# Marks of a scatter made by ScalarE out of turned numbers, and fp32 comparisons with the adds among them

## The chip, the cores and the metric

The kernel runs on one core of a Trainium2 chip. The metric is the device time of one execution in microseconds. The kernel before takes 2736.56 us (median of 3 runs, 2733.67 to 2737.91).

## The reference

A graph of 6250 nodes with 128 features and 100,000 edges, sorted roughly by target, goes through two layers. Only the first one's core matters here:

```
h   = relu(layernorm(x))
Wh  = h @ W
score = Wh[src] @ a1 + (h[src] * cos(theta[edge_type]) + c_r) @ W_r @ a2 + Wh[dst] @ a3
e   = exp(-leaky_relu(score))                       # one number per edge
x  += elu(segment_sum(e * Wh[dst], src) / segment_sum(e, src))
x  += segment_sum(relu((layernorm-relu(x) @ weight[edge_type_8])[src] + bias), dst)
```

So the first layer needs, for every edge, the row of its target node, and sums the rows by source node.

## The kernel before, in words

The kernel has five stages. It prepares positions and a table of node rows (until some 130 us). The **scatter stage** takes the edges in order of their target, in chunks of 128 edges, and writes for each edge the row of its target to a place in DRAM (`rows_d`) that is sorted by source. The **stage of the sums** reads these rows back in order of their source, computes the edge weight and adds the weighted rows to windows of 128 nodes in SBUF. Two further stages make the messages of the second layer and sum them with gathers (from 1550 us on).

A **group of the scatter stage** is 8 chunks (`GA = 8`); there are 26 turns of 4 groups, 104 groups in all. One group goes like this.
- SyncE loads 8 x 128 edge records into `rec_a`.
- VectorE (`mark_records`, L1067 on) subtracts the start of the chunk's window (`rel_a`, L1072), so each edge has the number of its target in the window, and compares it with 0 to 127: `one_a`, a one-hot of 128 x 1024 bf16 numbers (L1074). Five more small instructions make the index of the row (`idx_a`) and copy two columns into the rows.
- TensorE turns the 8 one-hots by transposes with the identity (`turn_marks`, L1603) into PSUM bank 0.
- ScalarE copies them to SBUF, `oneT_a` (`copy_marks`, L1361).
- TensorE picks rows of the table with them, 24 matmuls (`pick_rows`; all matmuls outside of transposes have the line of the helper, L1507).
- ScalarE copies the rows from three banks to `rows_a` (`copy_rows`, L1370).
- GpSimd issues 8 indirect DMAs that scatter the rows to `rows_d` (L750). It waits for `a_idx` and for ScalarE's last copy. The rings of records, rows and indices have 4 places (`HA`), and VectorE waits for the landing of the scatter of 4 groups before (`a_sent`) ahead of L1080.

The first 44 groups or so run alone. The other 60 run **beside the sums**, from about 612 to 1306 us. In that loop, a step is one group of the sums (3 blocks of 256 edges), and every second step also has one group of the scatter. The order on each engine is written out by hand in `steps_of`:
- VectorE, step k: the adds of group k-3 from PSUM bank 7 into the windows (`add_sums`, L1187, three adds that depend on each other; the numbers of the windows are loaded into registers ahead of them), the marks of group k+2 (`one_hot`, L1151, one comparison of 128 x 768 bf16 numbers), the cap of the weights of k-1 (`cap`, L1177), the scores of k (`score`, L1162 to L1170). In even steps `mark_records` follows.
- TensorE, step k: turn the marks of k+1 (L1668), the scores of k, the weighted sums of k-2, and in even steps the pick of a scatter group, in odd ones the turn of the next one's marks.
- ScalarE, step k: in even steps first the copy of the scatter marks (L1361); then the weight of k-1 (L1433), the copy of the turned marks of k+1 (L1417), the relative numbers of k+3 (`relative`, L1408), the weighing of the marks of k-1 (`weigh`, L1425, six activations), and in odd steps the copy of the rows (L1370).

After the last scatter GpSimd itself makes the marks of the remaining 60 groups of sums (L763), six comparisons for each group.

Of the kernel before, what the change touches and what calls it, by code (L numbers as in the profile page):

```python
# [12 lines left out]
ds = bass.ds  # L13
# [83 lines left out]
def build(nc, x, src, dst, t100, t8, emb, w1, b1, w2, b2, c_r, W, W_r, a, w8, bias, out):  # L97
    with ExitStack() as ctx:
# [150 lines left out]
        rel_a = sb("rel_a", [P, 2, GA])  # L249
# [12 lines left out]
        one_b, oneT_b, one_a, oneT_a = ring_of(0, HO), ring_of(1, 2), ring_of(2, 2), ring_of(3, 2)  # L262
# [115 lines left out]
        a_one = sem("a_one")  # L378
# [431 lines left out]
        def _(dve):  # L810
# [257 lines left out]
            def mark_records(i, j):  # L1068

                p, n = j % 2, i * HA + j  # L1070
                dve.wait_ge(a_rec[j], 16 * GA * (i + 1))
                link(v.tensor_tensor(rel_a[:, p, :], rec_a[:, j, :, F_DST], tab_w["d"][:, ds(n * GA, GA)], ALU.subtract))  # L1072
                since(dve, a_turned, n - 1)
                v.tensor_tensor(one_a[:, p, :, :], iota_cb[:, :].unsqueeze(1).to_broadcast([P, GA, P]),  # L1074
                                rel_a[:, p, :].unsqueeze(2).to_broadcast([P, GA, P]), ALU.is_equal).then_inc(a_one, 1)

                link(v.scalar_tensor_tensor(q_a[:, p, :], rel_a[:, p, :], -127.0, rel_a[:, p, :], ALU.add, ALU.mult))
                link(v.tensor_scalar(m_a[:, p, :], q_a[:, p, :], 0.0, OUT, ALU.is_gt, ALU.mult))
                since(dve, a_sent[j], 16 * GA * i)
                v.tensor_copy(rows_a[:, j, :, C_SRC:ROW], rec_a[:, j, :, F_SRC:F_TYPE + 1])  # L1080
                v.tensor_tensor(idx_a[:, j, :], m_a[:, p, :], rec_a[:, j, :, F_POS], ALU.add).then_inc(a_idx, 1)

            def mark_turn(i):
                steps.turn(i, 3 * HA, 7)
                for j in range(HA):
                    mark_records(i, j)
# [4 lines left out]
            steps.turn(0, 3 * HA, 7)  # L1091
# [54 lines left out]
            def one_hot(i, k):  # L1146

                g = i * KT + k
                dve.wait_ge(b_rel, g + 1)
                since(dve, b_onew, g + 1 - HO)  # L1150
                v.tensor_tensor(one_b[:, k % HO, :, :], iota_cb[:, :].unsqueeze(1).to_broadcast([P, CB, P]),  # L1151
                                rel_b[:, k % 2, :, :].rearrange("p b q -> p (b q)").unsqueeze(2).to_broadcast([P, CB, P]),
                                ALU.is_equal).then_inc(b_one, 1)
# [25 lines left out]
            def add_sums(i, k):  # L1179

                g = i * KT + k
                w = entries(ENG.DVE, "s", 1, g * GS, GS, NW - 1)
                dve.wait_ge(b_sum, g + 1)
                since(dve, b_added, g)
                for b in range(GB):
                    here = acc[:, ds(w[b], 1), :].rearrange("p o c -> p (o c)")
                    add = v.tensor_tensor(here, here, bank[7][:, b * ACC:(b + 1) * ACC], ALU.add)  # L1187
                    if b < GB - 1:
                        link(add)
                    else:  # L1190
                        add.then_inc(b_added, 1)

            def steps_of(i, ks=range(KT), beside=True):

                records = beside and not (isinstance(i, int) and not 0 <= i < BOTH - 1)
                steps.turn(i, 4 * KT + (3 * HA if records else 0), 1 if beside else BOTH + 1)
                for k in ks:
                    for d, make in ((ADD, add_sums), (MARK, one_hot), (CAP, cap), (0, score)):
                        to, slot = i + (k + d) // KT, (k + d) % KT
                        if isinstance(i, int):  # L1200
                            due = 0 <= to * KT + slot < (BESIDE if make is one_hot else SUMS)
                        else:
                            due = beside or make is not one_hot
                        if due:
                            make(to, slot)
                    if records and k % 2 == 0:
                        mark_records(ALONE + 1 + i, k // 2)
# [99 lines left out]
        def _(act):  # L1307
# [48 lines left out]
            def copy_marks(i, j):  # L1356
# [78 lines left out]
            def steps_of(i, ks=range(KT), beside=True):  # L1435
# [67 lines left out]
        def _(pe):  # L1503
# [285 lines left out]
```

## Time and profile before

| | |
|---|---|
| time, median of 3 runs | 2736.56 us (2733.67 to 2737.91) |
| the profiled execution's own time | 2734.13 us |
| its span | 2732.3 us |
| TensorE, matmuls | 1787.6 us busy, 65% |
| VectorE | 1685.8 us, 62% |
| ScalarE | 955.0 us, 35% |
| GpSimd | 1968.3 us, 72% |
| mean granted TensorE clock | 0.803 of full speed |

The span is the time from the first to the last instruction of one profiled execution. A busy time is the union of an engine's instructions. PE is TensorE, PEld its weight load, DVE VectorE, ACT ScalarE, POOL GpSimd and SP SyncE; a q behind the name is the engine's sequencer. In a row of a timeline, several instructions of one line and engine that follow closely are merged into one (x6) and their time is from the first start to the last end, so it overlaps the next row's start.

### The profile page before, as it was taken

The page shows a single profiled execution, that of the slowest core. Times are in us where ns is not written, and L with a number is a line of the kernel's source. Part 1 is how long each engine was busy: PE and PEld are TensorE (multiplying, and loading weights), DVE is VectorE, ACT ScalarE, POOL GpSimd, SP SyncE. Part 2 cuts the span into 40 slices and gives each one's busy share as a digit, 9 for nine tenths or more (in the row PEclk, how much of TensorE's full clock was granted, in tenths as well). Part 3 has the DMA queues.
Part 4 walks back from the last instruction along what each step waited for, and adds up shares of the span by engine and source line. Part 5 has one row for each costly group of instructions (what it writes and reads, how often), then busy time and mean ns, then how long its engine had stood idle before and what let it go on. Part 6 is the DMA issues. An engine that isn't in the chain of part 4 may idle for free.

```text
span 2732.3 us, 62766 instructions
## 1 busy us (share of the span) xinstructions
PE 1787.6 (65%) x13921; PEld 1491.5 (55%) x13922; DVE 1685.8 (62%) x6702; ACT 955.0 (35%) x2685; POOL 1968.3 (72%) x2127
## 2 busy tenths in 40 slices
PE   2777654438888888888788577555555555555554
PEld 2555433327777777667677433555555555555554
DVE  6754451118777777777677675556565565565654
ACT  1622212217767777677788675000000000000000
POOL 0777777777777777777899611777777777777774
PEclk8865656559999999999999888777777777777766
DMA  3022222225444444443333345222222222222225
GB/s 88 20 57 66 52 63 53 54 68 133 115 114 116 117 117 112 112 123 104 88 107 105 91 182 212 55 55 54 55 55 54 55 54 54 55 55 54 55 54 80
DMA packets 397064, 226.26 MB, mean 83 GB/s; under 512 B 276854, under 2 KB 362896, under 8 KB 396970
## 3 DMA queue, kind: packets, MB, share of 16 engines
q1 hardware_dynamic: 344490, 119.28, 18.9%
q0 software_dynamic: 52480, 105.88, 14.1%
q8 instruction: 39, 0.64, 0.1%
q14 instruction: 55, 0.45, 0.1%
HBM read 140.75 MB, written 87.57 MB: 84 GB/s over the span
## 4 chain that ended last, share of the span: by engine, by line
PE 27%; issue 23%; DVE 19%; POOL 14%; DMA 6%; DVEq 4%; ACT 4%; SPq 2%; ACTq 0%; POOLq 0%
PE bank L1507 26%; POOL rows_d L750 12%; DMA rows_d<-area,idx_a 5%; DVE xs L1289 5%; DVE onehots L1162 4%; DVE area L1187 3%; ACT onehots L1425 3%; DVE onehots L1281 3%; DVEq L420 2%; POOL work L763 1%; DVEq L1187 1%; DVE cap_b L1177 1%; DVE sc_b L1168 1%; SPq L575 1%; PE bank L1668 1%
## 5 line engine op out<-in xcount | busy, mean ns | idle before, releaser
L750 POOL DMA_INDIRECT rows_d<-area,idx_a x832 | 917.3, 1103 | 261.8 <-issue 251.7
L801 POOL DMA_INDIRECT area<-msg_d,rec_c x808 | 763.8, 945 | 355.5 <-issue 348.2
L1507 PE MATMUL bank<-area,onehots 128*128 128x128 f32 x3232 | 574.5, 355 | 460.1 <-DVE onehots L1281 232.2
L1507 PEld LDWEIGHTS bank<-area,onehots 128*128 128x128 f32 x3232 | 545.8, 265 | 489.4 <-issue 485.3
L1507 PE MATMUL bank<-table,work 128*128 x5736 | 564.8, 229 | 35.2 <-issue 30.4
L1507 PEld LDWEIGHTS bank<-table,work 128*128 128x128 bf16 x5736 | 435.0, 99 | 160.5 <-issue 63.2
L1289 DVE TENSOR_TENSOR xs<-xs,bank 128x256 f32 x808 | 338.0, 418 | 225.7 <-PE bank L1507 109.9
L1425 ACT ACTIVATE onehots<-work,cap_b 128x128 f32<-128x128 bf16 x1080 | 334.8, 392 | 103.9 <-DVE cap_b L1177 98.6
L1507 PE MATMUL bank<-xs,onehots 128*128 128x130 f32 x2160 | 296.3, 289 | 101.0 <-DVE area L1187 100.4
L1281 DVE TENSOR_SCALAR onehots<-table,rel_c 128x256 f32<-128x256 f32 x808 | 248.5, 368 | 145.8 <-PE bank L1507 140.0
L1507 PEld LDWEIGHTS bank<-xs,onehots 128*128 128x128 f32 x2160 | 265.7, 197 | 117.1 <-issue 96.8
L1162 DVE SCALAR_TENSOR_TENSOR onehots<-iota_c,xs,bank 128x100 bf16<-128x100 f32 x1080 | 271.4, 312 | 14.8 <-PE bank L1507 13.6
L1187 DVE TENSOR_TENSOR area<-area,bank 128x130 f32 x540 | 157.0, 291 | 159.4 <-issue 92.9
L763 POOL TENSOR_SCALAR work<-iota_cb,rel_b 128x128 bf16<-128x128 bf16 x360 | 209.2, 601 | 19.7 <-issue 11.9
L1361 ACT COPY work<-bank 128x1024 bf16<-128x1024 bf16 x104 | 105.5, 1014 | 283.9 <-PE bank L1603 276.6
L1080 DVE COPY area<-rec_a 128x16 f32<-128x16 f32 x104 | 22.3, 214 | 293.2 <-DMA rows_d<-area,idx_a 290.8
L1603 PE MATMUL bank<-identb,work 128*128 128x128 bf16 x832 | 82.5, 259 | 182.6 <-DVE work L1074 175.2
L1417 ACT COPY work<-bank 128x768 bf16<-128x768 bf16 x180 | 143.7, 798 | 121.3 <-PE bank L1668 120.5
L1603 PEld LDWEIGHTS bank<-identb,work 128*128 128x128 bf16 x832 | 66.5, 117 | 192.0 <-DVE work L1074 165.2
L1370 ACT COPY area<-bank 128x387 f32<-128x387 f32 (+1 forms) x312 | 125.0, 440 | 74.6 <-PE bank L1507 52.7
L1074 DVE TENSOR_TENSOR work<-iota_cb,rel_a 128x1024 bf16<-128x1024 bf16 x104 | 127.4, 1225 | 5.4 <-DVE rel_a L1072 0.2
L1408 ACT ACTIVATE rel_b<-xs,tab_w_s 128x2 f32<-128x2 f32 x540 | 121.4, 294 | 16.5 <-DMA xs<-rows_d 16.5
(217 smaller groups left out, 1589.1 us busy)
## 6 DMA issues: line engine op xcount, KB each, us to landing
xs<-rows_d SPq DMA_DIRECT2D x540, 132.0 KB
msg_d<-area SPq DMA_DIRECT2D x49, 512.0 KB, 2.6
rec_a<-rec_d SPq DMA_DIRECT2D x832, 2.5 KB
rows_d<-area,idx_a POOLq DMA_INDIRECT x832
rec_c<-rec_d SPq DMA_DIRECT2D x808, 2.5 KB
area<-msg_d,rec_c POOLq DMA_INDIRECT x808
out_x<-xs SPq DMA_DIRECT2D x1, 3072.0 KB
xs<-in_x SPq DMA_DIRECT2D x6, 448.0 KB, 6.4
```

The costliest lines, as they stand in the source:

```text
L750: nc.gpsimd.indirect_dma_start(out=rows_d[0:E + (PARTS - 1) * TAIL, :], out_offset=bass.IndirectOffsetOnAxis(ap=idx_a[:, j, c:c + 1], axis=0),
L763: last = nc.gpsimd.tensor_scalar(one_b[:, k % HO, c, :], iota_cb[:, :], rel_b[:, k % 2, c // QB, c % QB:c % QB + 1], None, ALU.is_equal)
L801: nc.gpsimd.indirect_dma_start(out=msg_c[:, g, j, :], out_offset=None, in_=msg_d[:, :], in_offset=bass.IndirectOffsetOnAxis(ap=rec_c[:, g, ...
L1074: v.tensor_tensor(one_a[:, p, :, :], iota_cb[:, :].unsqueeze(1).to_broadcast([P, GA, P]), rel_a[:, p, :].unsqueeze(2).to_broadcast([P, GA, ...
L1162: last = v.scalar_tensor_tensor(junk_b[:, c, :], iota_c[:, 0:R], rows_b[:, k, c // QB, c % QB, C_TYPE:ROW], bank[5 + c // GB][:, (c % GB) ...
L1187: add = v.tensor_tensor(here, here, bank[7][:, b * ACC:(b + 1) * ACC], ALU.add)
L1281: last = v.tensor_scalar(one_c[:, g % (HC // 2), j, :], wide[:, :], rel_c[:, g, j:j + 1], None, ALU.is_equal)
L1289: link(v.tensor_tensor(here, here, bank[2 * g + j // 2][:, j % 2 * WIDE:(j % 2 + 1) * WIDE], ALU.add))
L1417: s.copy(oneT_b[:, k % 2, :, :].rearrange("p j e -> p (j e)"), bank[4][:, :].bitcast(BF16)[:, 0:CB * P]).then_inc(b_oneT, 1)
L1425: last = s.activation(onew_b[:, p, c, :], one_b[:, k % HO, c, :], ACT.Copy, scale=cap_b[:, p, c:c + 1])
L1507: return t_.matmul(o, l, r, start=start, stop=stop)
L1603: last = t_.transpose(bank[0][:, :].bitcast(BF16)[:, c * P:(c + 1) * P], one_a[:, j % 2, c, :], identb[:, :])
```

## The change

The one-hot of the scatter stage is no longer made by VectorE. VectorE makes the differences in bf16 and signals them. TensorE turns, for each chunk, the column of differences repeated 128 times; in PSUM each partition e then holds the differences of all 128 edges. ScalarE makes `|e - difference|` (`Abs`, with the partition's number as bias) and then `relu(1 - that)`, which is 1 where they are equal and 0 elsewhere. The first activation stands where the copy stood in an even step, the second behind the copy of the sums' turned marks.

The marks of the sums are six comparisons of 128 numbers each, with fp32 numbers 0 to 127 as input and bf16 as output, where there was one of 768 bf16 numbers. Four of them stand ahead of the three adds, one between the first and the second add, one between the second and the third.

```diff
-        rel_a = sb("rel_a", [P, 2, GA])
+        rel_a = sb("rel_a", [P, 2, GA], BF16)
...
     def mark_records(i, j):
-                link(v.tensor_tensor(rel_a[:, p, :], rec_a[:, j, :, F_DST], tab_w["d"][:, ds(n * GA, GA)], ALU.subtract))
                 since(dve, a_turned, n - 1)
-                v.tensor_tensor(one_a[:, p, :, :], iota_cb[:, :].unsqueeze(1).to_broadcast([P, GA, P]),
-                                rel_a[:, p, :].unsqueeze(2).to_broadcast([P, GA, P]), ALU.is_equal).then_inc(a_one, 1)
-
+                v.tensor_tensor(rel_a[:, p, :], rec_a[:, j, :, F_DST], tab_w["d"][:, ds(n * GA, GA)],
+                                ALU.subtract).then_inc(a_rel, 1)
+                dve.wait_ge(a_rel, n + 1)
...
-            def one_hot(i, k):
+            def await_marks(i, k):
                 g = i * KT + k
                 dve.wait_ge(b_rel, g + 1)
                 since(dve, b_onew, g + 1 - HO)
-                v.tensor_tensor(one_b[:, k % HO, :, :], iota_cb[:, :].unsqueeze(1).to_broadcast([P, CB, P]),
-                                rel_b[:, k % 2, :, :].rearrange("p b q -> p (b q)").unsqueeze(2).to_broadcast([P, CB, P]),
-                                ALU.is_equal).then_inc(b_one, 1)
+            def one_hot(i, k, blocks):
+                for c in blocks:
+                    last = v.tensor_scalar(one_b[:, k % HO, c, :], iota_c[:, :], rel_b[:, k % 2, c // QB, c % QB:c % QB + 1],
+                                           None, ALU.is_equal)
+                return last
...
+                    if marking:
+                        await_marks(*place(k, MARK))
+                        one_hot(*place(k, MARK), range(0, CB - 2))
+                    if adding:
+                        to, slot = place(k, ADD)
+                        g = to * KT + slot
+                        w = windows_of(to, slot)
+                        dve.wait_ge(b_sum, g + 1)
+                        since(dve, b_added, g)
+                        added = steps.put(add_block(w, 0))
+                    if marking:
+                        one_hot(*place(k, MARK), range(CB - 2, CB - 1))
+                    if adding:
+                        steps.after(added)
+                        added = steps.put(add_block(w, 1))
+                    if marking:
+                        one_hot(*place(k, MARK), range(CB - 1, CB)).then_inc(b_one, 1)
+                    if adding:
+                        steps.after(added)
+                        add_block(w, 2).then_inc(b_added, 1)
...
+            def distances(i, j):
+                p, n = j % 2, i * HA + j
+                act.wait_ge(a_turned, n + 1)
+                s.activation(dist_a[:, p, :, :].rearrange("p j e -> p (j e)"), bank[0][:, :].bitcast(BF16)[:, 0:GA * P],
+                             ACT.Abs, bias=iota_p[:, 0:1], scale=-1.0).then_inc(a_dist, 1)
+            def make_marks(i, j):
+                p, n = j % 2, i * HA + j
+                act.wait_ge(a_dist, n + 1)
                 since(act, a_got[BANKS_A - 1], n - 1)
-                s.copy(oneT_a[:, p, :, :].rearrange("p j e -> p (j e)"), bank[0][:, :].bitcast(BF16)[:, 0:GA * P]).then_inc(a_oneT, 1)
+                s.activation(oneT_a[:, p, :, :].rearrange("p j e -> p (j e)"), dist_a[:, p, :, :].rearrange("p j e -> p (j e)"),
+                             ACT.Relu, bias=ones[:, 0:1], scale=-1.0).then_inc(a_oneT, 1)
...
                     if k % 2 == 0 and records(k // 2) and not (isinstance(i, int) and i == 0 and k == 0):
-                        copy_marks(ALONE + i + j // HA, j % HA)
+                        distances(ALONE + i + j // HA, j % HA)
                     if valid(CAP, k):
                         weight(i + (k + CAP) // KT, (k + CAP) % KT)
                     if valid(TURN, k):
                         copy_one_hot(i + (k + TURN) // KT, (k + TURN) % KT)
+                    if k % 2 == 0 and records(k // 2) and not (isinstance(i, int) and i == 0 and k == 0):
+                        make_marks(ALONE + i + j // HA, j % HA)
...
             def turn_marks(i, j):
-                pe.wait_ge(a_one, n + 1)
-                since(pe, a_oneT, n)
+                pe.wait_ge(a_rel, n + 1)
+                since(pe, a_dist, n)
                 for c in range(GA):
-                    last = t_.transpose(bank[0][:, :].bitcast(BF16)[:, c * P:(c + 1) * P], one_a[:, j % 2, c, :], identb[:, :])
+                    last = t_.transpose(bank[0][:, :].bitcast(BF16)[:, c * P:(c + 1) * P],
+                                        rel_a[:, j % 2, c:c + 1].to_broadcast([P, P]), identb[:, :])
```

Outside the loop beside the sums, both new activations follow each other where the copy stood. `dist_a` takes the place of `one_a` in SBUF.

## Rows read from the trace of the kernel before

**Rows 1.** The page's costliest groups; busy us, mean ns, idle us before them, its releaser.
```profile
L750 POOL DMA_INDIRECT rows_d<-area,idx_a x832 | 917.3, 1103 | 261.8 <-issue 251.7
...
L1281 DVE TENSOR_SCALAR onehots<-table,rel_c 128x256 f32<-128x256 f32 x808 | 248.5, 368 | 145.8 <-PE bank L1507 140.0
```

**Rows 2.** GpSimd's groups in 130 to 612 us, then in 612 to 1306 us.
```profile
L750 POOL DMA_INDIRECT rows_d<-area,idx_a x361 | 367.0, 1017 | 118.2 <-issue 108.8 <-ACT area L1370 9.2 <-DVE idx_a L1081 0.3
...
L750 POOL DMA_INDIRECT rows_d<-area,idx_a x472 | 551.3, 1168 | 143.9 <-issue 143.3 <-ACT rel_b L1408 0.3 <-DVE idx_a L1081 0.3
```

**Rows 3.** Timeline beside the sums: start us, us taken, engine, line, [idle before].
```profile
1000.65 1.23 DVE L1074 TENSOR_TENSOR work<-iota_cb,rel_a 128x1024 bf16<-128x1024 bf16 x1
...
1000.93 1.79 POOL L750 DMA_INDIRECT rows_d<-area,idx_a  x1 [0.30 <-issue]
...
1008.86 0.95 DVE L1151 TENSOR_TENSOR work<-iota_cb,rel_b 128x768 bf16<-128x768 bf16 x1
...
1009.41 1.24 POOL L750 DMA_INDIRECT rows_d<-area,idx_a  x1 [0.31 <-issue]
...
1010.96 0.97 POOL L750 DMA_INDIRECT rows_d<-area,idx_a  x1 [0.30 <-issue]
```

**Rows 4.** Who waited for whom, 612 to 1306 us: total us, times, longest.
```profile
POOL rows_d L750 <- issue: 143.3, 470, 0.3
...
ACT onehots L1425 <- DVE cap_b L1177: 90.7, 57, 3.2
...
DVE area L1187 <- issue: 62.6, 115, 1.3
DVE area L1080 <- DMA rows_d<-area,idx_a: 25.9, 35, 2.0
```

**Rows 5.** Prices: comparisons, weight loads; issues, min/median/max ns, 267-277 us and gathers.
```profile
2.28 0.28 DVE L826 TENSOR_SCALAR ident<-iota_c,iota_p 128x128 f32<-128x128 f32 x1
2.48 0.28 DVE L827 TENSOR_SCALAR identb<-iota_c,iota_p 128x128 bf16<-128x128 f32 x1
...
313.63 0.18 PEld L1507 LDWEIGHTS bank<-area,earlier 125*125 125x125 bf16 x1 [0.46 <-DVE work L1028]
...
313.68 0.23 PEld L1507 LDWEIGHTS bank<-work,pick 113*125 113x125 f16 x1
...
L750 POOL DMA_INDIRECT rows_d<-area,idx_a x8: 971/1010/1014, 266.9 to 276.0; - x8
...
L801 POOL DMA_INDIRECT area<-msg_d,rec_c x808: 940/944/1146, 1693.5 to 2702.4; - x162
```

**Rows 6.** Timeline of TensorE's pick and of ScalarE behind it.
```profile
1010.50 3.06 PE L1507 MATMUL bank<-table,work 128*128 x24
...
1014.09 0.80 ACT L1417 COPY work<-bank 128x768 bf16<-128x768 bf16 x1 [1.68 <-PE bank L1668]
...
1017.12 1.86 ACT L1425 ACTIVATE onehots<-work,cap_b 128x128 f32<-128x128 bf16 x6 [1.66 <-DVE cap_b L1177]
...
1018.88 1.11 ACT L1370 COPY area<-bank 128x387 f32<-128x387 f32 x3
1019.88 1.02 ACT L1361 COPY work<-bank 128x1024 bf16<-128x1024 bf16 x1
1020.79 0.22 ACT L1433 ACTIVATE wg_b<-lr_b 128x6 f32<-128x6 f32 x1
1020.90 0.80 ACT L1417 COPY work<-bank 128x768 bf16<-128x768 bf16 x1
1021.58 0.69 ACT L1408 ACTIVATE rel_b<-xs,tab_w_s 128x2 f32<-128x2 f32 x3
1022.15 1.87 ACT L1425 ACTIVATE onehots<-work,cap_b 128x128 f32<-128x128 bf16 x6
```

**Rows 7.** The comparisons L1074 beside the sums, first and last; GpSimd's first own marks.
```profile
L1074 DVE TENSOR_TENSOR work<-iota_cb,rel_a x56: 1224/1224/1227, 619.7 to 1260.8; 128x1024 bf16<-128x1024 bf16 x56
...
1306.40 6.96 POOL L763 TENSOR_SCALAR work<-iota_cb,rel_b 128x128 bf16<-128x128 bf16 x12
```

More of the change, by code:

```diff
@@ L260, in ring_of @@
             return work[:, at:at + SIZES[n]].bitcast(BF16).rearrange("p (h s e) -> p h s e", h=h, e=P)
-        one_b, oneT_b, one_a, oneT_a = ring_of(0, HO), ring_of(1, 2), ring_of(2, 2), ring_of(3, 2)
+        one_b, oneT_b, dist_a, oneT_a = ring_of(0, HO), ring_of(1, 2), ring_of(2, 2), ring_of(3, 2)
         w8_sb = work[:, 0:R8 * P].rearrange("p (r n) -> p r n", n=P)
@@ L377, in build @@
         a_idx = sem("a_idx")
-        a_one = sem("a_one")
+        a_rel = sem("a_rel")
+        a_dist = sem("a_dist")
         a_turned = sem("a_turned")
@@ L1083, in mark_turn @@
             def mark_turn(i):
-                steps.turn(i, 3 * HA, 7)
+                steps.turn(i, 2 * HA, 7)
                 for j in range(HA):
@@ L1089, in sums_table @@
                 make_table(1 + t, tot[f"s{t}"], TAIL, KS[t], KD + sum(KS[:t]), NW, -P, EDGES[t], ROWS[t])
-            steps.turn(0, 3 * HA, 7)
+            steps.turn(0, 2 * HA, 7)
             mark_records(0, 0)
@@ L1177, in cap, with windows_of @@
                 v.tensor_scalar(cap_b[:, p, :], wg_b[:, p, :], TOP, None, ALU.min).then_inc(b_cap, 1)
[L1179 to L1191, printed above, removed]
+            def windows_of(i, k):
+                return entries(ENG.DVE, "s", 1, (i * KT + k) * GS, GS, NW - 1)
@@ L1193, in steps_of, with add_block, place, valid @@
+            def add_block(w, b):
+                here = acc[:, ds(w[b], 1), :].rearrange("p o c -> p (o c)")
+                return v.tensor_tensor(here, here, bank[7][:, b * ACC:(b + 1) * ACC], ALU.add)
             def steps_of(i, ks=range(KT), beside=True):
                 records = beside and not (isinstance(i, int) and not 0 <= i < BOTH - 1)
-                steps.turn(i, 4 * KT + (3 * HA if records else 0), 1 if beside else BOTH + 1)
-                for k in ks:
[L1198 to L1205, printed above, removed]
+                steps.turn(i, 4 * KT + (2 * HA if records else 0), 1 if beside else BOTH + 1)
+                def place(k, d):
+                    return i + (k + d) // KT, (k + d) % KT
+                def valid(k, d, end=SUMS):
+                    return not isinstance(i, int) or 0 <= i * KT + k + d < end
+                for k in ks:
+                    adding = valid(k, ADD)
+                    marking = valid(k, MARK, BESIDE) and (beside or isinstance(i, int))
+                    if marking:
[18 more added lines that the diff above has]
+                        add_block(w, 2).then_inc(b_added, 1)
+                    if valid(k, CAP):
+                        cap(*place(k, CAP))
+                    if valid(k, 0):
+                        score(*place(k, 0))
@@ L1354, in _, with copy_marks @@
             act.wait_ge(first_out, 16)
-            def copy_marks(i, j):
+            def distances(i, j):
                 p, n = j % 2, i * HA + j
                 act.wait_ge(a_turned, n + 1)
-                since(act, a_got[BANKS_A - 1], n - 1)
-                s.copy(oneT_a[:, p, :, :].rearrange("p j e -> p (j e)"), bank[0][:, :].bitcast(BF16)[:, 0:GA * P]).then_inc(a_oneT, 1)
+                s.activation(dist_a[:, p, :, :].rearrange("p j e -> p (j e)"), bank[0][:, :].bitcast(BF16)[:, 0:GA * P],
[3 more added lines that the diff above has]
+                act.wait_ge(a_dist, n + 1)
+                since(act, a_got[BANKS_A - 1], n - 1)
+                s.activation(oneT_a[:, p, :, :].rearrange("p j e -> p (j e)"), dist_a[:, p, :, :].rearrange("p j e -> p (j e)"),
+                             ACT.Relu, bias=ones[:, 0:1], scale=-1.0).then_inc(a_oneT, 1)
+            def copy_marks(i, j):
+                distances(i, j)
+                make_marks(i, j)
             def copy_rows(i, j):
```

## The prediction, made before the changed kernel had run

> **What bounds the kernel now.** I started with the page's costliest groups [rows 1]. The first row is the indirect DMA of the scatter stage, issued by GpSimd: 832 of them, 1103 ns on the mean, and the idle time before them is almost all "issue". So GpSimd has work waiting for it throughout. Then I asked for the same group in the two stretches in which it runs [rows 2]: scatter alone (130 to 612 us) and scatter beside the weighted sums (612 to 1306 us). In the second the 472 issues are back to back: 143.3 of 143.9 us of idle time are "issue", 0.30 us before each one, and no wait of weight is left. GpSimd sets the pace there, and in the first stretch after its start.
>
> The third view is the timeline of one period [rows 3]. An undisturbed issue takes 0.97 us. The one that starts at 1000.93, 0.28 us into VectorE's comparison of 1024 bf16 numbers (1.23 us, L1074), takes 1.79. The one of 1009.41, during the comparison of 768 bf16 numbers (L1151), takes 1.24. These two comparisons are what stretches the issues: both read two operands from SBUF. The sum of the stretch over the stage is 551.3 - 472 x 0.972 = 92.5 us, alone 367.0 - 361 x 0.972 = 16.1 us [rows 2], together 108.6 us. That is all that faster marks can give GpSimd.
>
> The fourth view is who waits for whom beside the sums [rows 4]. VectorE waits only 25.9 us for the landing of a scatter before it reuses the ring, over some 56 periods. So its own queue is nearly as long as GpSimd's: a period is (1260.8 - 619.7)/55 = 11.66 us [rows 7], and VectorE's without that wait is 11.66 - 25.9/56 = 11.2. GpSimd's is 8 x 1.275 = 10.2 plus 92.5/59 = 1.57 of stretch, which is 11.8.
>
> **The change part by part.** A period beside the sums is one group of 8 chunks and two groups of sums.
>
> VectorE, scatter marks: the comparison L1074 goes, 1.22 us a period, 104 times. The subtraction, the products and the copies stay, with the same number of waits on itself. TensorE now turns a repeated column of the bf16 differences where it turned the one-hot: 8 transposes as before. The only price may be the weight load of a repeated column. The nearest rows load 125 columns in 0.18 us plainly and in 0.23 us repeated, at the lower clock of that stretch [rows 5]: at most 8 x 0.05 = 0.4 us a period, at least nothing. I take 0, as TensorE turns these at the end of an odd step, beside ScalarE's queue.
>
> VectorE, marks of the sums: one comparison of 768 numbers in 0.95 us becomes six of 128 with an fp32 input and a bf16 output. The very form ran at the start: from 2.28 to 2.48 us, so 0.20 us each in a row [rows 5], 1.18 us for six. That is 0.25 more per group. Against it stand two things. The last two comparisons lie in the gaps between the three dependent adds, which start 0.43 us apart and last 0.29. And the window numbers that VectorE's sequencer loads ahead of the first add, 62.6/115 = 0.54 us of "issue" [rows 4], are loaded behind four queued comparisons (0.78 us). So a group costs 4 x 0.20 + 2 x 0.43 + 0.29 = 1.9 us where it took 0.54 + 1.16 + 0.87 = 2.6. Per period VectorE saves 1.2 + 2 x 0.65 = 2.5 us: 11.2 becomes 8.7. If the loads are not hidden, it is 9.8, still under everything else.
>
> ScalarE: the copy of 1024 turned marks, 0.91 us from its start to the next one's [rows 6], becomes two activations of 1024, each with a column of biases. One reads PSUM, the other SBUF. From below each costs 0.91. From above: the weighing of 128 numbers with a column for scale takes 1.76/6 = 0.29, and 128 numbers at the copy's rate only 0.11 to 0.12, so the column and SBUF add 0.17, and 1.08 is the upper end. I take 1.05 each, nearer the weighing, which has the same kind of operand. ScalarE gets 1.2 us more per period.
>
> GpSimd's stretch: the 1024 comparisons go, so their part goes for certain: 16.1 us alone, and in the other stretch about 56 x 0.82 (1.79 - 0.97) = 46 us. The other 46 us came from the 768 comparisons. What do twelve short ones a period cost instead? From above, the same share of their time as now: 1.57 of 1.22 + 2 x 0.95 = 3.1 us is half, so 1.2 us a period. From below nothing. The nearest rows are the comparisons of 256 fp32 numbers against a column, 808 of them [rows 1] beside the gathers, whose issues take 940 ns at the least and 944 at the median [rows 5]. In a closer stretch, 267 to 277 us, VectorE does nothing but 49 comparisons with fp32 in and bf16 out, and the eight issues beside them have a median of 1.01 us and none over that [rows 5], 0.04 more than undisturbed: that would be 0.3 us a period if all eight issues lay beside comparisons, which fill a quarter of it. I take 0.1 us a period, and keep 1.2 for the range.
>
> On the two-operand comparison, the Trainium skill (SBUF — State Buffer, "Who interferes with whom") says that a VectorE instruction with two SBUF inputs contends with a GpSimd instruction that reads SBUF, and the stretch at L1074 agrees, 1.79 against 0.97 us. The same section says that a single-source comparison in a two-port mode takes the shared ports too and blocks GpSimd fully. By that rule the new comparisons would hold GpSimd as well; the 944 ns of the gathers speak against it, and it is a rival below.
>
> **What is late next.** GpSimd without stretch needs 10.2 + 0.1 = 10.3 us a period. The ring TensorE-ScalarE must fit beneath it. I read it from the start of a pick (24 matmuls) to the next [rows 6]: pick and turn until ScalarE's copy starts, 1010.50 to 1014.09, 3.59; that copy 0.68; the relative numbers 0.57; the weighing 1.76; the three row copies 1.00; then new the distances 1.05; the weight 0.11; the next copy 0.68; new the marks 1.05, and some 0.15 until TensorE sees their end. Sum 10.65 us. Before, the copy of marks stood ahead of the weight, and the ring was 3.59 + 0.68 + 0.57 + 1.76 + 1.00 + 1.0 = 8.6. So now the ring, not GpSimd, is the longest thing by 0.35 us, a new wait of the pick for the marks.
>
> The end: marks started at 619.7 and will at 604. 55 periods of 10.65 end at 1190. The last group still has to be turned, picked and copied (by the code's order a period and a half of steps, 16 to 18 us) and issued (10.2): GpSimd is free at 1190 + 28 = 1218 to 1219, where it was at 1306.4 [rows 7]. It used to trail VectorE's last mark by 45 us, since it was the slowest; it won't now. That is a gain of 87 us: 55 x 1.01 = 56 of periods, 16 alone, the rest from the shorter trail. What follows is paced by GpSimd's own marks and is not touched. The first group pays 1.2 us less on VectorE and 1.15 more on ScalarE: nothing.
>
> The profiled execution had a span of 2732.3 us and a time of 2734.1, 2.4 under the median of the runs, 2736.6. Span 2732.3 - 87 = 2645, time **2647 us**.
>
> **The rivals.**
> 1. GpSimd stays the bound: the activations are nearer 0.91 than 1.05, and the ring is under 10.3. Then all the stretch but 5 us goes: 2734.1 - 104 = 2630. For it: two activations at 0.91 give a ring of 10.37. Against: both have a column operand.
> 2. The short comparisons hold GpSimd by their two-port mode. At today's share, 1.2 us a period, its period is 11.4: 0.37 x 59 = 22 us are gained and 16 alone, 2696. If they block it for their whole length, 12 x 0.197 = 2.36 us, the period is 12.56 against 11.8: 45 us lost, 16 gained, **2763: slower than before**. It turns slower where the hold is over 1.57 + 16/59 = 1.84 us a period, 78% of their time. For it: the long ones cost 67% of their time (0.82 of 1.22). Against: the 808 beside the gathers. The page named above is this rule.
> 3. No change: ScalarE's wait for the capped weights, 90.7/57 = 1.6 us once a period [rows 4], stays in the ring. 10.65 + 1.6 = 12.25 us, 55 of them end at 1278, and with 28 behind them GpSimd is free at 1306, as now: 2734. Against: the wait is there because VectorE is late, and it gets 2.5 us earlier.
>
> **How the numbers follow.** The ring, 2638 to 2662: 0.50. GpSimd bound, 2624 to 2638: 0.22. Short comparisons hold it in part, 2662 to 2720: 0.16; so much that it is slower: 0.05. No change: 0.04. Slower for a reason not seen: 0.03. Its three runs lie within 0.16%, so 0.2%, 5 us, is what can be told. Faster 0.88, same 0.04, slower 0.08. The range takes in the first two and the lower half of the third: 2627 to 2690.
>
> **What would show it.** Right, if the issues of the scatter have a mean under 1000 ns; if idle time of GpSimd ended by a row copy of ScalarE appears beside the sums, some 0.3 us a period; if TensorE's pick waits for the marks of the second activation; if the six comparisons start 0.20 us apart and the "issue" before the first add is gone; if GpSimd starts its own marks at about 1220. Wrong, if the mean of the issues stays over 1050 (rival 2), if GpSimd is never idle beyond 0.30 us (rival 1), or if ScalarE still waits for the cap each period (rival 3).

## The result, and the profile after

The changed kernel took 2703.38 us (median of 4 runs, 2702.40 to 2704.82) against 2735.42 for the kernel before (4 runs). The ratio is 0.988, 95% interval 0.9865 to 0.990: faster by 32 us, 1.2%, where 87 to 90 were forecast. The time lies 13 us above the predicted range. The profiled execution has a span of 2700.6 us against 2732.3.

The next lines are from the page of the changed kernel. The first is the row of the DMA queue that brings instructions (packets, MB, share of the DMA engines); the others are costly groups in the same form as [rows 1]. The line numbers are those of the changed kernel. L751 was L750, L1190 was L1187, L1461 was L1425. L1155 are the new comparisons. The two activations are L1383 and L1391.

```profile
q14 instruction: 116, 0.95, 0.1%
...
L751 POOL DMA_INDIRECT rows_d<-area,idx_a x832 | 812.2, 976 | 332.8 <-issue 319.1
...
L1461 ACT ACTIVATE onehots<-work,cap_b 128x128 f32<-128x128 bf16 x1080 | 334.2, 393 | 27.9 <-DVE cap_b L1181 27.8
...
L1155 DVE TENSOR_SCALAR work<-iota_c,rel_b 128x128 bf16<-128x128 f32 x720 | 179.2, 311 | 108.7 <-ACT onehots L1461 51.2
...
L1383 ACT ACTIVATE work<-bank,iota_p 128x1024 bf16<-128x1024 bf16 x104 | 116.2, 1117 | 252.2 <-PE bank L1641 252.1
...
L1190 DVE TENSOR_TENSOR area<-area,bank 128x130 f32 x540 | 156.2, 289 | 59.2 <-issue 33.5
```

The change did to GpSimd what it should: its 832 issues have a mean of 976 ns where they had 1103 [rows 1]. Of 108.6 us of stretch 3.5 are left. But the idle time ahead of them has grown from 261.8 to 332.8 us. The next views say where. First GpSimd's group beside the sums (612 to 1280 us), the counterpart of [rows 2]:

```profile
L751 POOL DMA_INDIRECT rows_d<-area,idx_a x461 | 450.1, 976 | 211.5 <-issue 207.8 <-DVE idx_a L1081 3.7
```

Every issue has 0.30 us ahead of it, whatever happens; 461 x 0.30 = 138 us. The other 73 us are real idle time, where the kernel before had next to none (143.9 us for 472). GpSimd no longer sets the pace. Then who waited for whom in the same stretch (total us, times, longest):

```profile
POOL rows_d L751 <- issue: 207.8, 449, 5.3
...
PE bank L1545 <- DVE area L1190: 93.3, 60, 4.6
...
DVE work L1155 <- ACT onehots L1461: 51.2, 51, 2.0
...
DVE work L1155 <- issue: 43.2, 14, 3.8
...
DVE area L1190 <- issue: 0.6, 2, 0.4
```

The row of 43.2 us is the find. VectorE stands in only 14 places, up to 3.8 us each, ahead of its comparisons, and the releaser is "issue": it waits for no other engine that the profile shows. Nothing in the trace of before looks like it; there the longest "issue" ahead of VectorE stood before its adds, 62.6 us in 115 pieces of at most 1.3 [rows 4]. The timeline shows one of these places (start us, us taken, engine, line, idle before):

```profile
1016.46 0.23 DVE L1172 SCALAR_TENSOR_TENSOR sc_b<-sel_b,c_all,xs 128x6 f32<-128x6 f32 x1
1016.72 0.17 DVE L1174 SCALAR_TENSOR_TENSOR lr_b<-sc_b 128x6 f32<-128x6 f32 x1
1020.14 0.87 DVE L1155 TENSOR_SCALAR work<-iota_c,rel_b 128x128 bf16<-128x128 f32 x4 [3.26 <-issue]
1021.12 0.29 DVE L1190 TENSOR_TENSOR area<-area,bank 128x130 f32 x1
1021.33 0.28 DVE L1155 TENSOR_SCALAR work<-iota_c,rel_b 128x128 bf16<-128x128 f32 x1
...
1022.34 1.88 PE L1545 MATMUL bank<-xs,onehots 128*128 128x130 f32 x7 [4.03 <-DVE area L1190]
```

L1174 is the last operation of the last step of a turn, and the comparison of 1020.14 the first operation of the next turn: the standstill is at the jump of VectorE's loop beside the sums. From 691 to 1207 us there are 12 such standstills, one a turn of eight steps (about 47 us), 3.2 to 3.8 us each and 41.0 us in sum. TensorE's sums then wait for the adds, 4.03 us in the row above. Between the standstills the period is close to what was forecast: 55 periods take 637.5 us (first and last subtraction of the scatter's marks, L1074 below), and without the standstills 596.5/55 = 10.85 us, against 10.65 predicted.

```profile
L1074 DVE TENSOR_TENSOR rel_a<-rec_a,tab_w_d x56: 163/168/170, 605.8 to 1243.3; 128x8 bf16<-128x8 f32 x56
...
L764 POOL TENSOR_SCALAR work<-iota_cb,rel_b x195: 593/604/636, 1277.5 to 1399.9; 128x128 bf16<-128x128 bf16 x195
```

GpSimd starts its own marks at 1277.5, where it did at 1306.4 [rows 7] and should have at about 1219.

### The profile page after: what moved, and what is told of

It is laid out like the page before. It is cut to its first block, busy times and chain, and to the rows that moved or that the text cites. A ratio compares the mean times of both kernels' runs of the same rounds, so it can differ in the third digit from the quotient of the medians.

```text
span 2700.6 us, 63366 instructions
## 1 busy us (share of the span) xinstructions
PE 1775.5 (66%) x13921; PEld 1489.2 (55%) x13922; DVE 1621.3 (60%) x7198; ACT 1064.5 (39%) x2789; POOL 1866.1 (69%) x2127
## 4 chain that ended last, share of the span: by engine, by line
PE 36%; issue 21%; DVE 14%; POOL 10%; ACT 10%; DVEq 3%; SPq 2%; DMA 2%; ACTq 1%; POOLq 0%
PE bank L1545 34%; POOL rows_d L751 7%; DVE xs L1312 4%; ACT onehots L1461 4%; DVE onehots L1304 3%; DVE onehots L1166 2%; ACT work L1391 2%; ACT work L1383 2%; PE bank L1707 2%; POOL work L764 1%; ACT rel_b L1444 1%; ACT area L1406 1%; DVE area L1190 1%; DVEq L421 1%; POOL table L733 1%
## 5 line engine op out<-in xcount | busy, mean ns | idle before, releaser
L751 POOL DMA_INDIRECT rows_d<-area,idx_a x832 | 812.2, 976 | 332.8 <-issue 319.1
L1545 PE MATMUL bank<-table,work 128*128 x5736 | 553.6, 231 | 45.0 <-issue 28.4
L1461 ACT ACTIVATE onehots<-work,cap_b 128x128 f32<-128x128 bf16 x1080 | 334.2, 393 | 27.9 <-DVE cap_b L1181 27.8
L1155 DVE TENSOR_SCALAR work<-iota_c,rel_b 128x128 bf16<-128x128 f32 x720 | 179.2, 311 | 108.7 <-ACT onehots L1461 51.2
L764 POOL TENSOR_SCALAR work<-iota_cb,rel_b 128x128 bf16<-128x128 bf16 x360 | 210.2, 605 | 22.2 <-issue 10.4
L1383 ACT ACTIVATE work<-bank,iota_p 128x1024 bf16<-128x1024 bf16 x104 | 116.2, 1117 | 252.2 <-PE bank L1641 252.1
L1190 DVE TENSOR_TENSOR area<-area,bank 128x130 f32 x540 | 156.2, 289 | 59.2 <-issue 33.5
L1641 PE MATMUL bank<-identb,rel_a 128*128 128x128 bf16 x832 | 81.2, 256 | 159.5 <-DVE rel_a L1074 150.2
L1641 PEld LDWEIGHTS bank<-identb,rel_a 128*128 128x128 bf16 x832 | 65.2, 115 | 168.6 <-DVE rel_a L1074 142.3
```

What stands on the lines that cost most here:

```text
L751: nc.gpsimd.indirect_dma_start(out=rows_d[0:E + (PARTS - 1) * TAIL, :], out_offset=bass.IndirectOffsetOnAxis(ap=idx_a[:, j, c:c + 1], axis=0),
L764: last = nc.gpsimd.tensor_scalar(one_b[:, k % HO, c, :], iota_cb[:, :], rel_b[:, k % 2, c // QB, c % QB:c % QB + 1], None, ALU.is_equal)
L1155: last = v.tensor_scalar(one_b[:, k % HO, c, :], iota_c[:, :], rel_b[:, k % 2, c // QB, c % QB:c % QB + 1], None, ALU.is_equal)
L1190: return v.tensor_tensor(here, here, bank[7][:, b * ACC:(b + 1) * ACC], ALU.add)
L1383: s.activation(dist_a[:, p, :, :].rearrange("p j e -> p (j e)"), bank[0][:, :].bitcast(BF16)[:, 0:GA * P], ACT.Abs, bias=iota_p[:, 0:1], s ...
L1461: last = s.activation(onew_b[:, p, c, :], one_b[:, k % HO, c, :], ACT.Copy, scale=cap_b[:, p, c:c + 1])
```

## Theories

What can an engine wait for at a jump, if not for another engine? One thing is the instructions of the loop's start. The queue of instructions moved 116 packets in the changed kernel and 55 in the kernel before. In the window from 700 to 1200 us, inside the loop, the row of that queue of the kernel before:

```profile
q14 instruction: 3, 0.02, 0.0%
```

and of the changed kernel:

```profile
q14 instruction: 54, 0.44, 0.3%
```

Each packet has 8192 bytes in the trace's records (0.44 MB/54). 54 packets in 500 us are five a turn. In the compiled program VectorE's loop body has 319 instructions before and 355 after: each of the eight steps of a turn has six comparisons where there was one, 40 more, and L1074 is gone four times. Count the program in blocks of 128 instructions, the content of one packet. The body of 319 happened to lie in three such blocks; the one of 355 lies in four.

Theory A: a body that touches four blocks is loaded anew in every turn, one that touches three stays in the engine. Then where the body starts decides, and moving it within its blocks by instructions ahead of the loop gives the 41 us back. Theory B: the standstill comes from the new order (something that the six comparisons and adds need at the jump) or from the mere length of the code, and moving it changes nothing.

The Trainium skill ("Runtime: NRT & Kernel Launch", "Instruction fetch mechanics") says that a taken branch whose target isn't among the instructions held forces a fetch before execution goes on, and that an engine other than TensorE holds 32 KiB, 512 instructions of 64 bytes, in two lines of 16 KiB. By these 64 bytes a packet of 8192 is the 128 instructions taken above. The first half agrees with the 3.26 us at the jump. By the second half bodies of 319 and 355 instructions (20 and 22 KB) would both be held when they lie in two lines. The packets here are of 8192 bytes and not of 16 KiB, and for the size of a load the measurement decides.

## The experiments

### Where the body lies: after_pad74 and after_pad40

```diff
+            for n in range(74):          # 40 in the other kernel
+                v.memset(spare[:, n:n + 1], 0.0)
             with dve.Fori(7, ALONE + 1) as i:
```

The clears write one column each of a tile that nothing reads. 74 of them put the body of 355 into three blocks, 40 leave it in four.

> The changed kernel with 74 one-column memsets of a spare tile on VectorE ahead of the loop of the scatter that runs alone, where VectorE has time; nothing else is changed. Theory 1, the place of the loop in the instruction stream: the body of VectorE's loop beside the sums has 355 instructions; in the changed kernel it lies in four blocks of 128 (8192 bytes), and with the block that is loaded ahead that is five; each turn loads five blocks and stands still for 3.3 to 3.8 us at the jump. 74 instructions further on, the body lies in three blocks: the stall goes in all of some 12 turns, and the loads of the queue named instruction stop between the third turn and the last. The time falls by some 12 x 3.6 = 43 us, from 2703 to 2660 (2652 to 2668). Theory 2, the stall comes from the length of the body or from something the jump waits for: it stays, 2703 (within 5 us).

> The same with 40 memsets, after which the body still lies in four blocks. Theory 1: the stall of 3.3 to 3.8 us a turn stays and so does the time, 2703 (within 5 us); the memsets themselves cost nothing. Theory 2: 2703 too. If padding of any length helps by itself, it falls towards 2660.

Measured: **after_pad74 2658.48 us** (2656.60 to 2660.39; before 2732.77, ratio 0.973, 0.9714 to 0.9746), **after_pad40 2703.79 us** (ratio 0.9895, 0.9878 to 0.9911). With 74 clears there is no standstill over 2.5 us beside the sums and 4 packets from 700 to 1200 us; with 40 there are 12 of 3.1 to 3.6 us and 55 packets, as without any. Four views of after_pad74. The queue of instructions (700 to 1200 us):

```profile
q14 instruction: 4, 0.03, 0.0%
```

GpSimd's group (612 to 1280 us):

```profile
L752 POOL DMA_INDIRECT rows_d<-area,idx_a x460 | 447.9, 974 | 169.5 <-issue 168.3 <-DVE idx_a L1082 1.2
```

Who waited for whom (612 to 1180 us):

```profile
ACT work L1456 <- PE bank L1710: 72.6, 50, 1.6
...
PE bank L1548 <- DVE area L1193: 41.5, 50, 1.2
...
DVE work L1158 <- issue: 8.4, 16, 1.2
```

And the first and last subtraction of the scatter's marks beside the sums:

```profile
L1075 DVE TENSOR_TENSOR rel_a<-rec_a,tab_w_d x56: 165/168/230, 605.2 to 1199.6; 128x8 bf16<-128x8 f32 x56
```

"Issue" ahead of the comparisons falls from 43.2 us (39.9 of them before 1180) to 8.4, TensorE's wait for the adds from 93.3 (78.4 before 1180) to 41.5, and the last subtraction comes at 1199.6 instead of 1243.3. The same instructions in the same order, 74 more of them, take 45 us less. B is refuted. Of the 43.7 us by which the last subtraction comes earlier, 41.0 are the twelve standstills and 0.6 the earlier start; the other 2 us stand in no single wait.

### The same standstill in the kernel before: before_pad40, before_pad74, before_pad90

The same clears in the kernel before, 40, 74 and 90 of them.

> The kernel before, its body of 319 instructions moved by 40, so that it lies in four blocks where it lay in three. Theory 1: VectorE now stands still for some 3 us at each jump here too and five blocks are loaded a turn; its queue of 4 x 11.2 us a turn becomes 48 where GpSimd needs 47, so the kernel gets slower by 10 to 45 us, 2745 to 2780. Theory 2, the stall belongs to the longer body of the changed kernel: 2735, and no stall.

> The kernel before with 74 memsets: its body lies in three blocks as before. Both theories: 2735 (within 5 us). It shows what the memsets cost by themselves.

> The kernel before with 90 clears of one column ahead of VectorE's loop: its body of 319 instructions starts 16 instructions behind the start of a block of 128 and lies in three blocks. Theory of the instruction loads: no standstill at the loop's jump, no more than 4 blocks loaded from 700 to 1200 us, 2733 to 2738 us (with 74 clears the body started just ahead of a block's start, stood still 12 times and took 18 us more). Rival, that the clears themselves or the code's length cost the time: 2750 again.

Measured: before_pad40 **2738.02 us** (ratio 1.0021, 1.0011 to 1.003), before_pad74 **2751.30 us** (1.0071, 1.0055 to 1.0088), before_pad90 **2732.10 us** (before 2730.78; 1.0002, 0.9992 to 1.0012). In before_pad40 and before_pad74 VectorE stands still 12 times for 3.6 to 4.0 us, with 57 and 56 packets from 700 to 1200 us; in before_pad90 it doesn't, with 3 packets.

Two expectations missed. That of before_pad74 put the body into three blocks. Its 56 packets and 12 standstills say four, so its place was reckoned a few instructions off: it begins just ahead of a block's boundary. Sixteen clears more bring it into three, as before_pad90 forecast, and the time is that of the kernel before. So clears as such cost nothing, and position decides. That of before_pad40 missed in size: 12 standstills of 3.7 us, 45 us, cost 5 to 7 us there (18 us in before_pad74) and 45 in the changed kernel. Who waited for whom in before_pad40 (612 to 1306 us):

```profile
POOL rows_d L751 <- issue: 137.8, 452, 0.3
...
DVE area L1190 <- issue: 97.3, 116, 4.0
```

The longest idle time of GpSimd stays 0.3 us although VectorE stands for up to 4.0, and so it is in before_pad74. GpSimd was the slowest and had work queued, so no standstill reached it as a wait. What it lost instead shows in the length of its issues. Its group in the same window, of before_pad40 and then of before_pad74:

```profile
L751 POOL DMA_INDIRECT rows_d<-area,idx_a x467 | 553.3, 1185 | 142.3 <-issue 137.8 <-DVE idx_a L1082 4.0 <-ACT area L1373 0.3
...
L751 POOL DMA_INDIRECT rows_d<-area,idx_a x458 | 554.8, 1211 | 139.6 <-issue 139.3 <-DVE idx_a L1082 0.3
```

The kernel before had 1168 ns [rows 2]. Over the 471 issues that start beside the sums the stretch beyond 0.972 us is 92.5 us before, 99.4 in before_pad40 and 110.8 in before_pad74. GpSimd ends its last scatter issue at 1306.4, 1313.3 and 1324.1 us: 7 and 18 us later, the stretch's increase both times. Most of it stands beside the comparison of 768 numbers (47.2, 52.4 and 64.6 us). So the standstills cost the kernel before nothing as waits. What grew is the time in which comparisons hold up issues, presumably because each standstill shifts the one against the other; why it grew more in before_pad74 isn't shown. In the changed kernel nothing is queued ahead of GpSimd, its longest wait is 5.3 us, and the standstill arrives in full.

What these kernels don't settle is the unit. A rule that a body is held when it touches at most two lines of 256 instructions sorts all eleven kernels of this document just as "at most three blocks of 128" does, by the starts of the bodies in the compiled programs. The packets show how the loads are made. At one jump of the changed kernel VectorE stops at 1064.1 us and goes on at 1067.4. Packets of 8192 bytes start at 1065.4, 1068.6, 1075.6, 1092.3 and 1107.9 us: one at a time, the last three some 16 us apart, about what 128 of 355 instructions take in a turn of 46 us. So the loads are single blocks of 128; in which unit they are kept stays open.

### One half at a time: act_only and compares_only

act_only has the two activations and keeps the one comparison of 768 numbers with the adds behind it; its body lies in three blocks. compares_only has the six comparisons with the adds among them and keeps L1074; 42 clears put its body into three.

```diff
 act_only
+                s.activation(dist_a..., ACT.Abs, bias=iota_p[:, 0:1], scale=-1.0)
...
 compares_only
-                v.tensor_tensor(one_b[:, k % HO, :, :], iota_cb..., rel_b..., ALU.is_equal)
+                for c in blocks:
+                    last = v.tensor_scalar(one_b[:, k % HO, c, :], iota_c[:, :], rel_b..., None, ALU.is_equal)
```

> Only the marks of the scatter stage are changed (ScalarE's two activations); the marks of the sums stay one comparison of 768 bf16 numbers with two SBUF operands, and VectorE's adds stay behind it. Its loop body beside the sums has 315 instructions and lies in three blocks of 128, so no instruction loading is due. Theory of the stretch: the part of L1074 goes (16 us alone, about 46 us beside), that of the 768 comparisons stays, about 0.8 us a period, so GpSimd's period is about 11.0 us and its issues beside the sums have a mean of 1060 to 1090 ns: 2672 to 2685 us. If the ring TensorE to ScalarE also gets the wait for VectorE's sums in it, up to 2700. Rival, that the stretch came from all of VectorE's 16-bit work and not from these two: issues under 1000 ns already here and 2660.

> Only the marks of the sums and the order of the adds are changed; the marks of the scatter stage stay one comparison of 1024 bf16 numbers on VectorE, copied by ScalarE. 42 clears of one column ahead of the loop put its body of 359 instructions into three blocks. Theory of the stretch: the part of the 768 comparisons goes (about 46 us beside the sums), that of L1074 stays (16 alone and 46 beside, 0.82 us an issue, once a period): period about 11.05 us, 2680 to 2695 us. ScalarE's ring is the old one, 8.6 us, and should never be the bound: GpSimd's idle time beside the sums is 'issue' at 0.3 us each. Rival, that the short comparisons hold GpSimd as much as the long one did: no gain, 2725 to 2740.

Measured: act_only **2663.33 us** (before 2730.78, ratio 0.9751, 0.9735 to 0.9768), compares_only **2658.59 us** (0.9727, 0.9711 to 0.9744). Both are below their range, by 9 and by 21 us. Each half alone gains 67 or 72 us, and both together, well placed, 74: the halves don't add. GpSimd's group beside the sums (612 to 1280 us), of act_only:

```profile
L751 POOL DMA_INDIRECT rows_d<-area,idx_a x462 | 485.1, 1050 | 140.9 <-issue 140.3 <-DVE idx_a L1081 0.3 <-ACT rel_b L1421 0.3
```

of compares_only:

```profile
L751 POOL DMA_INDIRECT rows_d<-area,idx_a x471 | 477.8, 1015 | 143.7 <-issue 142.5 <-DVE idx_a L1082 0.6 <-ACT onehots L1451 0.3
```

and the first and last comparison L1075 (L1074 of before) of compares_only:

```profile
L1075 DVE TENSOR_TENSOR work<-iota_cb,rel_a x56: 1224/1225/1287, 619.7 to 1191.5; 128x1024 bf16<-128x1024 bf16 x56
```

In both GpSimd is back to back (0.30 us ahead of each issue), so it is the bound, with 8 x (1.050 + 0.305) = 10.8 us a period in the one and 8 x (1.015 + 0.305) = 10.6 in the other (10.4 by the 55 periods of the last row, which end before the stretch does). The surprise is the mean of 1015 ns with L1074 still there. Each issue can be set beside the comparison that it overlaps. In the kernel before, 64 issues overlap L1074 and carry 46.0 us of stretch, 0.72 each. In compares_only 88 overlap it and carry 17.6 us, 0.20 each. What differs is when the issue starts. In the kernel before 40 of the 64 start 0.27 to 0.30 us into the comparison, and each is stretched by some 0.81 us. In compares_only none does; 10 start 0.05 to 0.2 us into it (0.95 us of stretch each) and 14 more 0.4 to 0.73 us into it (0.37 to 0.68 each), but 42 start ahead of it and 18 in its last 0.3 us. None of those that started ahead is stretched by more than 0.004 us, in either kernel. So an issue that began first isn't disturbed, and one that begins within the comparison ends late by about what is left of it. In the kernel before the comparison and an issue met at the same place period after period, 0.28 us apart in [rows 3]; in compares_only they drift. So the 46 us put down to L1074 overstated what it costs once the other comparison is gone.

### What stretches an issue: before_fp32

```diff
-                v.tensor_tensor(one_b[:, k % HO, :, :], iota_cb[:, :].unsqueeze(1)...
+                v.tensor_tensor(one_b[:, k % HO, :, :], iota_c[:, :].unsqueeze(1)...
```

> The kernel before, with one operand changed: the numbers 0 to 127 with which the marks of the sums are compared (L1151) are read as fp32 and not as bf16; it is still one comparison of 768 with two operands in SBUF. If having two SBUF operands is what stretches GpSimd's issues, the stretch stays or grows with the comparison's length: issues beside the sums 1160 ns or more, 2735 to 2760 us. If it is the comparison's 16-bit mode, which an fp32 operand would end, its stretch goes (about 46 us), at the price of some 0.4 us a group on VectorE: issues at about 1080 ns, 2695 to 2715 us.

Measured: **2731.11 us** (before 2730.78, ratio 1.0001, 0.9991 to 1.001). The comparison's own length didn't change either, 954 ns with an fp32 operand, and the issues beside it carry 42.9 us of stretch where they carried 44.8. Their mean beside the sums is 1165 ns, as the first of the two expectations had it; the time lies 4 us under that one's range:

```profile
L750 POOL DMA_INDIRECT rows_d<-area,idx_a x455 | 530.1, 1165 | 138.7 <-issue 138.7
...
L1151 DVE TENSOR_TENSOR work<-iota_c,rel_b 128x768 bf16<-128x768 f32 x118 | 112.5, 954 | 12.4 <-ACT rel_b L1408 12.2 <-ACT onehots L1425 0.2
```

The type of this operand is not the cause. As the comparison's length stayed too, no faster mode ended with the bf16 operand, so the run leaves open what such a mode would do. Against the long comparison stand the six of the changed kernel, each with one tile and a column of scalars: the 459 issues of after_pad74 beside the sums are stretched by 0.7 us in all. What differs is the form, two full operands in SBUF, and the length. A long comparison with a column alone wasn't run, so that the two operands are the cause is argued and not shown.

### The new bound: turn_first

The forecast called the ring from TensorE's pick through ScalarE and back the new bound. In after_pad74 ScalarE has one wait of weight, 72.6 us for the sums' turned marks (the view above), and TensorE turns these behind the pick. If the ring is the bound, turning them ahead of the pick must shorten the period. This kernel is after_pad74 with one move in TensorE's even steps:

```diff
                     if k % 2 == 0 and records(k // 2):
+                        turn_one_hot(i + (k + TURN + 1) // KT, (k + TURN + 1) % KT, beside)
                         pick_rows(ALONE + i + j // HA, j % HA)
```

and the next odd step leaves that turning out.

> The changed kernel with 74 clears of one column ahead of VectorE's loop (after_pad74, 2658 us) and one move on TensorE: in even steps it turns the marks of the sums ahead of the scatter's pick instead of behind it, so the pick's 3.1 us no longer stand in front of ScalarE's copy of the turned marks. In after_pad74 ScalarE waits for that copy 1.4 us once a period (72.6 us over 50 waits from 612 to 1180 us), and the period is 10.81 us against 10.2 of GpSimd's issues. Theory of the ring: it shortens by more than 0.6 us, GpSimd becomes the bound with 0.30 us ahead of each issue, period 10.2 to 10.35, GpSimd's last issue starts at about 1197 to 1205 and the time is 2626 to 2636 us. Rival, that the marks' arrival at the pick (ScalarE's second activation) or VectorE is the longer way: the pick starts later by as much, the period stays 10.7 to 10.9 and the time 2655 to 2660 us.

Measured: **2638.49 us** (2634.32 to 2646.81, 5 runs; before 2730.78, ratio 0.9667, 0.9648 to 0.9686), just above the expected range, and 18 to 20 us less than after_pad74 (18 with the kernel before measured beside each). The profiled execution was the fastest of the five, 2634.32 us, with a span of 2632.5. GpSimd's group (612 to 1280 us):

```profile
L752 POOL DMA_INDIRECT rows_d<-area,idx_a x459 | 446.8, 973 | 148.2 <-issue 142.2 <-DVE idx_a L1082 6.1
```

Who waited for whom (612 to 1180 us):

```profile
ACT onehots L1464 <- DVE cap_b L1184: 44.7, 52, 1.0
```

The subtractions:

```profile
L1075 DVE TENSOR_TENSOR rel_a<-rec_a,tab_w_d x56: 163/167/229, 604.5 to 1178.3; 128x8 bf16<-128x8 f32 x56
```

The period falls from (1199.6 - 605.2)/55 = 10.81 to (1178.3 - 604.5)/55 = 10.43 us, and GpSimd's idle time beyond 0.30 us an issue from 31 to 10 us. ScalarE's wait for the turned marks (72.6 us in after_pad74) is no longer among the long ones; in its place ScalarE waits 44.7 us for the capped weights. So the ring was the bound, and behind it lie GpSimd at about 10.2 and that wait. This kernel is 3.3% faster than the kernel before and 2.2% faster than the changed one, by the ratios to the kernel before.

## Why the prediction was wrong

Point by point, with the two numbers that each step got: in the changed kernel, and in after_pad74, where the body is well placed.

- **The stretch goes: right.** 108.6 us of stretch were put down to the two comparisons; 3.5 us are left in the changed kernel, 1.3 in after_pad74. The short comparisons were given 0.1 us a period (5 in all). Rival 2, that they hold GpSimd, is refuted for these: 0.7 us over 459 issues. By the rule of the Trainium skill ("SBUF — State Buffer", "Who interferes with whom") a comparison in a two-port mode would have held it; the trace doesn't show in which mode they run.
- **Comparisons and adds: right.** The comparisons start about 0.2 us apart (four take 0.87 us), the adds 0.44 us (1021.12 to 1021.56), and the "issue" ahead of the adds beside the sums has fallen from 62.6 us [rows 4] to 0.6.
- **The activations: right.** 1.00 and 1.05 us from start to start where 1.05 was taken. TensorE's weight loads of the repeated column have a mean of 116 ns (130 to 1180 us), those of the dense marks had 117: no price, as taken.
- **No wait for the cap: right.** Beside the sums ScalarE waited 90.7 us for it in 57 places [rows 4]; now 19.6 us in 16, so rival 3 is out.
- **The ring is the bound: right, its size a little small.** 10.65 us were worked out, 10.81 measured in after_pad74 and 10.85 between the standstills of the changed kernel. In the timeline of after_pad74 below ScalarE's copy starts 3.68 us behind the pick (3.59 taken) and the next pick 1.30 us behind the second activation's start (1.20 taken):

```profile
1012.33 1.12 ACT L1386 ACTIVATE work<-bank,iota_p 128x1024 bf16<-128x1024 bf16 x1
...
1014.12 1.17 ACT L1394 ACTIVATE work<-work,ones 128x1024 bf16<-128x1024 bf16 x1
...
1015.42 3.15 PE L1548 MATMUL bank<-table,work 128*128 x24 [0.18 <-ACT work L1394]
...
1019.10 0.80 ACT L1456 COPY work<-bank 128x768 bf16<-128x768 bf16 x1 [1.41 <-PE bank L1710]
```

  Over the 55 periods that is 9 us. Rival 1 had GpSimd as the bound: wrong, as its idle time shows (some 30 us beyond 0.30 an issue in after_pad74). The forecast sign was idle time of GpSimd ended by ScalarE's row copy; the profile puts it all down to "issue", so it is the run turn_first that shows the ring.
- **VectorE is "still under everything else": this step failed.** Its period was summed from its operations (8.7 to 9.8 us) and compared with 10.65, and its instructions were never counted. 36 more of them in the loop's body cost no time as work, but put the body into a fourth block, and once a turn VectorE stood for 3.4 us. That is 41 to 45 us, half of the expected gain. No rival held it; "slower for a reason not seen" had 0.03.
- **The trail: too short.** From the last mark to GpSimd's own marks 28 to 29 us were reckoned, 34 are measured (1243.3 to 1277.5, and 1199.6 to 1233.6 in after_pad74): about 5 of it is GpSimd's wait for ScalarE's first weights ahead of its own marks, here in the changed kernel:

```profile
1277.54 7.17 POOL L764 TENSOR_SCALAR work<-iota_cb,rel_b 128x128 bf16<-128x128 bf16 x12 [5.05 <-ACT onehots L1461]
```

  In the kernel before GpSimd came late and had no such wait [rows 7].

The balance of the spans: 2645 predicted; 1 us of a later start, 9 of the period, 5 of the trail, less 2 in what follows: 2658, and after_pad74 has 2657.5. With the 43.7 us by which the last subtraction comes later in the changed kernel (1243.3 - 1199.6) it is 2701, and the changed kernel has 2700.6. Without the instruction loads the forecast of 2647 would have stood 11 us under the measured 2658, and that lies in the range.

## What to carry to other kernels

A change that adds instructions to a loop on one engine has a price that no operation's duration shows: count the instructions of the body and see in how many blocks it lies. In a profile the sign is a wait of some microseconds put down to "issue", once a turn at the loop's first operation, with more packets in the queue of instructions; moving the body by a few dozen cheap instructions, or shortening it, shows it within one run. And a standstill or a stretch is worth what the slowest engine loses by it: the same 45 us of VectorE cost 5 and 18 us behind a slow GpSimd, through other collisions and not through waits, and 45 beside a fast one.

## What was new about the hardware

- VectorE's instructions arrive in packets of 8192 bytes, 128 instructions each. A loop body of 315, 319, 355 or 359 instructions in three blocks causes no loads in its turns (3 to 5 packets in 500 us). Bodies of 319 and 355 in four blocks are loaded anew, five packets a turn, with 3.1 to 4.0 us of standstill at each jump. That five come for four, and three stay, fits a store of four blocks of which one is always filled ahead; only the counts and times of the packets are shown.
- An indirect DMA's issue on GpSimd that begins inside a VectorE comparison of two SBUF tiles is held until about its end (by 0.81 us when it begins 0.28 us into 1.23), bf16 or fp32 alike. One that began ahead of it isn't. Which case occurs is a matter of phase: the same 56 comparisons cost GpSimd 46.0 us in one kernel and 17.6 in another.
- 720 short comparisons of one fp32 tile with a column, to bf16, leave these issues at 974 to 976 ns.
